# Returning the routed rows by stores and indirect gathers in place of indirect scatters, with one expert unit moved behind the routed tiles

## The chip, the cores and the metric

The kernel runs on one core of a Trainium2 chip. The metric is device time in microseconds (us). The kernel before takes 305.67 us, the median of three runs (305.54 to 306.4).

## What is computed

Two layers of gated cross attention and mixture-of-experts feed-forward act on x of shape (8, 128, 128), with a context of (8, 120, 128):

```python
x = x + tanh(g_xattn[0]) * attention_16_heads(layernorm(x), ctx)
x = x + tanh(g_ffn[0])   * moe0(layernorm(x))   # 8 experts, hidden 256, top 2
x = x + tanh(g_xattn[1]) * attention_1_head(layernorm(x), ctx)
x = x + tanh(g_ffn[1])   * moe1(layernorm(x))
```

The last line is the one that matters here:

```python
out = silu(xf @ Ws1 + bs1) @ Ws2 + bs2          # shared expert
for e in range(8):                              # E = 8 experts, hidden 512
    h = silu(xf @ We1[e] + be1[e]) @ We2[e] + be2[e]
    out = out + w[:, e] * h                     # w is 0 but for each token's top 2
```

## The kernel before, in words

A token is one of 1024 rows of 128 values; half 0 is the batches 0 to 3, half 1 the batches 4 to 7 (HALF = 512 tokens each, HB = 4 batches). One Python list, `schedule`, gives the order of all items; each engine walks it and emits its own part of each item, so the order of the list is the order of every in-order queue. Semaphores join the engines; eight PSUM banks are handed out by a planner in the order of the list.

The last feed-forward treats the halves differently. For half 0 every expert is computed for all tokens, in "units" (3, 0, e), and (3, 0, E) and (3, 1, E) are the shared expert of the two halves. A unit is four chunks "up" (lines 1224 to 1226, three matmuls of 128x512 each, then SiLU on ScalarE, line 785) and four "part" items "down" (line 1251), whose sum VectorE adds to x with the token's weight (line 1146).

For half 1 only the chosen experts are computed. "rank" (lines 1383 and 1012) counts the tokens of each expert and gives each pair of token and choice a slot in the DRAM tensor `xs_hbm`, 512 rows for each expert, cleared at the start by a store of zeros (line 550). GpSimd then scatters the rows in four pairs of indirect DMAs (line 676), each pair behind the landing of the one before (line 674). "tiles" and "pages" (lines 1023 to 1053) work out which pages of 128 rows are filled, for 15 tiles (TILES), and which expert each has. SyncE loads the numbers of experts and pages into registers, issues the w1 weights of the first four tiles (line 573), waits for all scatters (line 574) and loads pages and weights in groups of four tiles (TG), the weights of the next group behind the pages of this one (lines 576 to 581). A row of `xs_hbm` has CW = 130 values: the 128 of the token, its number plus one (0 marks a row of padding), and its second choice plus one.

On TensorE "gT" transposes the pages of a group (line 1401), "upt" multiplies a tile with its w1 (line 1411), ScalarE applies SiLU (line 795), "dnt" multiplies with we2 (line 1418), VectorE copies the result back into the tile's place in `x_rows` (line 1074). VectorE works out in "gT" (lines 1065 to 1072) for each row where its result belongs: row 1 + token for a first choice, HALF further for a second one, a place behind both for padding. GpSimd scatters each tile's results there, into `ys_hbm` (line 685), as each tile is done. Once all 15 have landed, SyncE reads them back with eight plain loads (line 587), and "comb" (line 1075) adds both results of each token to x.

The order of this stage comes from `add_second_units`. For the units ahead of the tiles (`ahead_of_tiles`: the shared expert of half 0 and the experts 0 to AHEAD - 1) it puts one entry of the list `rest` into each gap between two pieces of TensorE's work: two gaps in the first unit, four in each further one. "rank" with the scatters is the 18th entry. Ahead of the last two parts of the last unit stands ("gT", 0). Then come the tiles (`tile_items`; ("gT", 1) stands behind the first two "upt"), then the units `behind_tiles`: (3, 1, E) and the experts from AHEAD on. "comb" stands ahead of the last "down".

Of the kernel before, what the change touches and what calls it, by code (L numbers as in the profile page):

```python
# [7 lines left out]
I32 = mybir.dt.int32  # L8
# [9 lines left out]
def flamingo_kernel(nc: bass.Bass, t, out: bass.AP):  # L18
# [27 lines left out]
    CW = C + 2  # L46
    FREE = 1 + 2 * HALF
# [29 lines left out]
    AHEAD = 7  # L77
# [100 lines left out]
    def with_gaps(items, after):  # L178
# [24 lines left out]
            [("wT", 3, 1), ("bias",)], [("b2", 3, 1)]]  # L203
# [3 lines left out]
    tile_items()  # L207
    add_second_units(behind_tiles, [], None, [])
# [50 lines left out]
    with ExitStack() as ctx:  # L259
# [3 lines left out]
        def sem(name):  # L263
            return ctx.enter_context(nc.semaphore(name))
# [37 lines left out]
        xhat_wide = sb("xhat", [128, B, CW])  # L302
        xhat = xhat_wide[:, :, 0:C]
# [17 lines left out]
        col_rows_all = sb("col_rows", [128, CW])  # L321
        col_rows, zero_rows = col_rows_all[0:ROWS, 0:128], col_rows_all[64:128]
# [78 lines left out]
        targets = sb("targets", [128, TILES], I32)  # L401
        target_f = sb("target_f", [128, TILES])
        second = sb("second", [128, TILES])
        pad_f = sb("pad_f", [128, TILES])
        free_row = sb("free_row", [128, TILES])
# [28 lines left out]
        x_rows_wide = w_kv[:, 0:TILES * CW].rearrange("p (j c) -> p j c", c=CW)  # L434
        x_rows = x_rows_wide[:, :, 0:C]
# [4 lines left out]
        xs_hbm = nc.dram_tensor("xs_hbm", (E * HALF + 128, CW), F32).ap()  # L440
        ys_hbm = nc.dram_tensor("ys_hbm", (FREE + SLOTS, C), F32).ap()
# [43 lines left out]
        xs_landed = [sem(f"xs_landed{j}") for j in range(TILES)]  # L485
        scattered = sem("scattered")
# [7 lines left out]
        targets_ready = sem("targets_ready")  # L494
        returned = sem("returned")
# [25 lines left out]
        def _(sp):  # L521
            def load(dst, src, name):
# [28 lines left out]
                 zero_rows.unsqueeze(1).broadcast_to([64, E * HALF // 64 + 2, CW]), "xs_clear")  # L551
# [24 lines left out]
            for g in range(TGROUPS):  # L576
                for j in group_tiles(g):
                    page = sp.snap(page_regs[j], min_val=0, max_val=E * PAGES)
                    sp.dma_start(x_rows_wide[:, j, :], pages[bass.ds(page, 1), :, :].rearrange("a s c -> (a s) c")) \
# [16 lines left out]
        def _(pool):  # L596
# [29 lines left out]
            for item in schedule:  # L626
# [19 lines left out]
                elif item[0] == "consts":  # L646
# [16 lines left out]
                    for b in range(HB):  # L663
                        nc.gpsimd.iota(xhat_wide[:, HB + b, C:C + 1], [[0, 1]], base=1 + 128 * b, channel_multiplier=1,
                                       allow_small_or_imprecise_dtypes=True).then_inc(tables_ready, 1)
                    nc.gpsimd.iota(free_row[:], [[128, TILES]], base=FREE, channel_multiplier=1,
                                   allow_small_or_imprecise_dtypes=True).then_inc(tables_ready, 1)
                elif item[0] == "scatter":
# [6 lines left out]
                    for k in range(2):  # L675
                        pool.indirect_dma_start(
                            out=xs_hbm, out_offset=bass.IndirectOffsetOnAxis(
                                ap=slots[:, k, i:i + 1].bitcast(U32), axis=0),
                            in_=xhat_wide[:, HB + i, :], in_offset=None).then_inc(scattered, 16)
# [125 lines left out]
        def _(dve):  # L805
# [57 lines left out]
            for item in schedule:  # L863
# [111 lines left out]
                elif kind == "hot":  # L975
# [9 lines left out]
                    if n == 3 and p == 1:  # L985
                        dve.wait_ge(tables_ready, 2 + TILES + PAGES + 1 + HB + 1)
                        link(nc.vector.tensor_scalar(xhat_wide[:, bs, C + 1], top_atf[:, bs, 1], 1.0, None, ALU.add))
# [24 lines left out]
                elif kind == "rank":  # L1012
# [5 lines left out]
                    for k in range(2):  # L1018
                        last = nc.vector.tensor_tensor(slot_k[:, k], hot[:, k, HB:B], slot_of[:], ALU.mult)
                    link(last)  # L1020
                    link(nc.vector.tensor_reduce(slot_f[:], slot_k[:], AX, ALU.add))
                    nc.vector.tensor_copy(slots[:], slot_f[:]).then_inc(slots_ready, 1)
                elif kind == "tiles":

                    key = ("rank",)
                    totals = ps(key)[:, HB * E:(HB + 1) * E]
                    nc.vector.tensor_tensor(more[:], totals.unsqueeze(2).broadcast_to([128, E, PAGES]),
                                            filled[:].unsqueeze(1).broadcast_to([128, E, PAGES]), ALU.is_gt) \
                        .then_inc(read(key), 1)
                    wait_read(dve, key)  # L1030
# [3 lines left out]
                    link(nc.vector.tensor_reduce(start_of[:], lowers[:], AX, ALU.add))  # L1034
                    link(nc.vector.tensor_tensor(
# [4 lines left out]
                elif kind == "pages":  # L1040
                    link(nc.vector.tensor_scalar(skipped[:], tiles_of[:], -1.0, float(PAGES), ALU.mult, ALU.add))
# [6 lines left out]
                    nc.vector.tensor_scalar(page_of[:], page_f[:], float(E * PAGES), None, ALU.min) \  # L1048
# [4 lines left out]
                        .then_inc(tile_hot_ready, 1)  # L1053
                elif kind == "bias":
                    copy_out(item, bias_t[:].rearrange("p c j -> p (c j)"), ps(item)[:, 0:HC1 * TILES])
                elif kind == "gT":
# [399 lines left out]
```

## Time and profile before

| | |
|---|---|
| median of three runs | 305.67 us |
| the profiled execution's own time | 306.4 us |
| its span, from the first to the last instruction | 304.7 us |
| PE busy (matmul) | 279.6 us, 92% |
| DVE busy | 192.5 us, 63% |
| ACT busy | 167.0 us, 55% |
| POOL busy | 96.0 us, 32% |
| mean granted TensorE clock | 0.994 of full |

The engines are PE (TensorE), DVE (VectorE), ACT (ScalarE), POOL (GpSimd) and SP (SyncE, which here only issues DMAs; SPq is its queue). L676 is line 676 of the kernel. A row of the timeline says when an engine began, for how long it was at it, what it did, how often, and, in brackets, how long it was idle before and what released it. The engines wait for one another by semaphores, and the releaser is inferred from these. The chain of waits follows the work that ended last back to the start: it shows which engine set the time at each moment. POOL's spans are rough. Records of a matmul in fp32 are two for each instruction of the program.

### The profile page before, as it was taken

The page shows a single profiled execution, that of the slowest core. Times are in us where ns is not written, and L with a number is a line of the kernel's source. Part 1 is how long each engine was busy: PE and PEld are TensorE (multiplying, and loading weights), DVE is VectorE, ACT ScalarE, POOL GpSimd, SP SyncE. Part 2 cuts the span into 40 slices and gives each one's busy share as a digit, 9 for nine tenths or more (in the row PEclk, how much of TensorE's full clock was granted, in tenths as well). Part 3 has the DMA queues.
Part 4 walks back from the last instruction along what each step waited for, and adds up shares of the span by engine and source line. Part 5 has one row for each costly group of instructions (what it writes and reads, how often), then busy time and mean ns, then how long its engine had stood idle before and what let it go on. Part 6 is the DMA issues. An engine that isn't in the chain of part 4 may idle for free.

```text
span 304.7 us, 6266 instructions
## 1 busy us (share of the span) xinstructions
PE 279.6 (92%) x2157; PEld 240.0 (79%) x2157; DVE 192.5 (63%) x607; ACT 167.0 (55%) x354; POOL 96.0 (32%) x144
## 2 busy tenths in 40 slices
PE   1999988789989989899999899999899999999995
PEld 0577865668878767788888699779689889999985
DVE  2798952688899997346767757655867722432106
ACT  2493346698886766423334564586716722556460
POOL 1167000666883443103006441010101540155510
PEclk9999999799999999999999999999999999999999
DMA  7799950000000000072000000000000145931122
GB/s 183 247 318 273 205 90 2 1 2 4 20 12 2 1 2 0 2 227 88 0 2 0 0 2 1 1 2 0 2 1 2 47 154 156 296 104 39 45 83 73
DMA packets 20526, 20.49 MB, mean 67 GB/s; under 512 B 2097, under 2 KB 15049, under 8 KB 20496
## 3 DMA queue, kind: packets, MB, share of 16 engines
q1 hardware_dynamic: 19088, 18.09, 22.1%
q0 software_dynamic: 1120, 1.88, 2.2%
q8 instruction: 18, 0.29, 0.4%
q10 hardware_dynamic: 288, 0.13, 0.2%
q14 instruction: 12, 0.10, 0.1%
HBM read 15.86 MB, written 4.24 MB: 66 GB/s over the span
## 4 chain that ended last, share of the span: by engine, by line
PE 65%; DVE 19%; POOL 5%; issue 4%; ACT 3%; DMA 2%; SPq 0%; DVEq 0%; ACTq 0%; POOLq 0%
PE bank L1251 10%; PE bank L1430 9%; PE bank L1224 7%; PE bank L1225 6%; PE bank L1226 6%; PE bank L1411 4%; PE bank L1418 4%; DVE xhat_sb L907 4%; PE bank L1209 4%; POOL p_sb L642 3%; DVE sum_sb L844 3%; PE bank L1169 2%; DMA ctx_tok_sb<-in_ctx 2%; PE bank L1180 2%; DVE negmax_sb L833 2%
## 5 line engine op out<-in xcount | busy, mean ns | idle before, releaser
L785 ACT ACTIVATE hT_sb<-bank,cols_sb 128x512 f32<-128x512 f32 x72 | 48.6, 689 | 52.9 <-PE bank L1226 52.4
L642 POOL TENSOR_TENSOR p_sb<-p_sb,recip_sb 128x480 f32<-128x480 f32 x32 | 31.6, 988 | 52.2 <-DVE recip_sb L847 52.2
L1146 DVE SCALAR_TENSOR_TENSOR x_sb<-bank,wts_sb,x_sb 128x128 f32<-128x128 f32 x96 | 27.0, 344 | 26.2 <-PE bank L1430 17.2
L1251 PEld LDWEIGHTS bank<-we_sb,hT_sb 128*128 128x128 f32 x320 | 37.1, 192 | 1.2 <-issue 0.5
L1251 PE MATMUL bank<-we_sb,hT_sb 128*128 128x128 f32 x320 | 38.0, 276 | 0.0
L694 POOL TENSOR_TENSOR rstd_sb<-veps_sb,minus_half_sb 128x4 f32<-128x4 f32 (+1 forms) x11 | 11.0, 998 | 66.8 <-DVE veps_sb L899 66.5
L1430 PE MATMUL bank<-w_sb,hT_sb 128*128 128x128 f32 x256 | 31.5, 276 | 0.0
L1430 PEld LDWEIGHTS bank<-w_sb,hT_sb 128*128 128x128 f32 x256 | 30.4, 192 | 1.2 <-issue 0.4
L1180 PE MATMUL bank<-ident_sb,p_sb 128*120 128x128 f32 x128 | 19.8, 280 | 7.7 <-POOL p_sb L642 7.4
L795 ACT ACTIVATE p_sb<-bank,bias_t_sb 128x128 f32<-128x128 f32 x60 | 17.0, 369 | 16.7 <-PE bank L1411 16.7
L1180 PEld LDWEIGHTS bank<-ident_sb,p_sb 128*120 128x120 f32 x128 | 13.6, 138 | 11.6 <-issue 10.1
L685 POOL DMA_INDIRECT ys_hbm<-w_kv_sb,targets_sb x15 | 14.4, 957 | 26.0 <-DVE w_kv_sb L816 23.2
L844 DVE TENSOR_REDUCE sum_sb<-p_sb 128x4 f32<-128x480 f32 x32 | 20.6, 642 | 0.1
L1169 PE MATMUL bank<-kT_sb,qT_sb 64*128 64x120 f32 x256 | 19.3, 293 | 0.1
L633 POOL TENSOR_TENSOR we_lo_sb<-we_sb,we_hi_sb 128x512 fp32r<-128x512 f32 x9 | 11.3, 1277 | 25.1 <-ACT we_hi_sb L714 25.1
L1169 PEld LDWEIGHTS bank<-kT_sb,qT_sb 64*128 64x128 f32 x256 | 16.4, 196 | 3.5 <-issue 3.5
L753 ACT ACTIVATE p_sb<-bank,negmax_sb 128x120 f32<-128x120 f32 x64 | 17.9, 371 | 1.2 <-DVE negmax_sb L831 1.2
L833 DVE TENSOR_REDUCE negmax_sb<-bank 128x4 f32<-128x480 f32 x16 | 10.4, 648 | 12.3 <-PE bank L1169 12.0
L1224 PE MATMUL bank<-xnT_lo_sb,we_hi_sb 128*128 128x512 f32 x40 | 17.0, 424 | 0.0
L816 DVE COPY w_kv_sb<-bank 128x128 f32<-128x128 f32 x15 | 4.4, 292 | 18.1 <-PE bank L1418 13.6
L1226 PE MATMUL bank<-xnT_hi_sb,we_lo_sb 128*128 128x512 f32 x40 | 15.8, 395 | 0.0
L1225 PE MATMUL bank<-xnT_hi_sb,we_hi_sb 128*128 128x512 f32 x40 | 15.8, 395 | 0.0
(217 smaller groups left out, 610.1 us busy)
## 6 DMA issues: line engine op xcount, KB each, us to landing
xs_hbm<-col_rows_sb SPq DMA_DIRECT2D x1, 2145.0 KB, 17.5
we_sb<-in_L_ffn_We SPq DMA_DIRECT2D x1, 2048.0 KB, 8.8
w_sb<-in_L_ffn_We SPq DMA_DIRECT2D x8, 256.0 KB, 4.1
w_after_sb<-in_L_ffn_We SPq DMA_DIRECT2D x7, 256.0 KB, 3.4
w_kv_sb<-in_L_xattn_w_kv SPq DMA_DIRECT2D x2, 512.0 KB, 6.8
w_sb<-in_L_ffn_w SPq DMA_DIRECT2D x1, 1024.0 KB, 9.7
w_kv_sb<-xs_hbm SPq DMA_DIRECT2D x15, 65.0 KB, 3.1
x_sb<-in_x SPq DMA_DIRECT2D x1, 512.0 KB, 7.2
```

Source lines behind the costliest of these rows:

```text
L642: nc.gpsimd.tensor_tensor(p0[j % 4], p0[j % 4], recip0[:, j % 2, :].unsqueeze(2) .broadcast_to([128, HG, SK]), ALU.mult).then_inc(probs_re ...
L753: last = nc.scalar.activation(p0[i % 4][:, h, :], ps(("s0", i))[:, SK * h:SK * (h + 1)], ACT.Exp, bias=negmax[:, 1, h:h + 1])
L785: nc.scalar.activation(hT[:, u % 2, c, :], ps(item)[:, :], ACT.Relu if n == 1 else ACT.Silu, bias=cols[:, col:col + 1]).then_inc(read(item ...
L844: link(nc.vector.tensor_reduce(sum0[:, j % 2, :], p0[j % 4], AX, ALU.add))
L1146: last = nc.vector.scalar_tensor_tensor(out=x[:, b, :], in0=ps(key)[:, C * i:C * (i + 1)], scalar=w, in1=x[:, b, :], op0=ALU.mult, op1=ALU ...
L1169: last = nc.tensor.matmul(dst[odd][:, SK * j:SK * (j + 1)], qT[r0:r0 + DH, c, 128 * b:128 * (b + 1)], kT[r0:r0 + DH, c, SK * b:SK * (b + 1 ...
L1180: last = nc.tensor.transpose(dst[0:SK, 128 * j:128 * (j + 1)], p0[m % 4][:, j, :], ident[:])
L1224: nc.tensor.matmul(dst, lh[:, cols_l], rl[:, cols_r], start=True, stop=False)
L1225: nc.tensor.matmul(dst, lh[:, cols_l], rh[:, cols_r], start=False, stop=False)
L1226: return nc.tensor.matmul(dst, ll[:, cols_l], rh[:, cols_r], start=False, stop=True)
L1251: last = nc.tensor.matmul(ps(key)[:, C * i:C * (i + 1)], hT[:, unit_at[(n, p, e)] % 2, c, 128 * i:128 * (i + 1)], we2[:, e, c, :], start=( ...
L1430: last = nc.tensor.matmul(dst[:, C * i:C * (i + 1)], hT[:, slot, c, 128 * i:128 * (i + 1)], w2[:, e, c, :], start=(c == 0), stop=(c == chu ...
```

## The change

The rows come back the other way round. VectorE works out, from the same ranks, where in a dense `ys_hbm` (tile after tile, 128 rows each) the two results of each token will lie (`y_slot_of` in "tiles", `pick_slots` in a new item "yslots", the last entry of `rest`). SyncE stores each group's results with one plain store when its tiles are done. GpSimd then gathers with eight indirect DMAs, in four pairs (new item "gather", which stands right behind the tiles), each pair behind the landing of the one before. The extra columns of a row go, so that rows of `xs_hbm` have 128 values (512 bytes) in place of 130 (520), and with them the operations that filled and read these. AHEAD goes from 7 to 6, so that expert 6's unit of half 0 is computed behind the tiles: three units there in place of two.

```diff
-    AHEAD = 7
+    AHEAD = 6
     ahead_of_tiles = [(3, 0, E)] + [(3, 0, e) for e in range(AHEAD)]
     behind_tiles = [(3, 1, E)] + [(3, 0, e) for e in range(AHEAD, E)]
...
-            [("wT", 3, 1), ("bias",)], [("b2", 3, 1)]]
+            [("wT", 3, 1), ("bias",)], [("b2", 3, 1)], [("yslots",)]]
     rest = add_second_units(ahead_of_tiles, rest, units[unit_at[ahead_of_tiles[0]] - 1], [("gT", 0)])
...
     tile_items()
+    schedule.append(("gather",))
     add_second_units(behind_tiles, [], None, [])
...
-        xhat_wide = sb("xhat", [128, B, CW])
-        xhat = xhat_wide[:, :, 0:C]
+        xhat = sb("xhat", [128, B, C])
...
-        xs_hbm = nc.dram_tensor("xs_hbm", (E * HALF + 128, CW), F32).ap()
-        ys_hbm = nc.dram_tensor("ys_hbm", (FREE + SLOTS, C), F32).ap()
+        xs_hbm = nc.dram_tensor("xs_hbm", (E * HALF, C), F32).ap()
+        ys_hbm = nc.dram_tensor("ys_hbm", (SLOTS, C), F32).ap()
...
-            sp.wait_ge(returned, 16 * TILES)
-            for i in range(HB):
-                for k in range(2):
-                    at = HALF * k + 1 + 128 * i
-                    sp.dma_start(y_of[:, k, i, :], ys_hbm[at:at + 128, :]).then_inc(gathered[i], 16)
+            for g in range(TGROUPS):
+                js = group_tiles(g)
+                wait_read(sp, ("dnt", js.stop - 1))
+                wait_read(sp, ("dnt", js.stop - 2))
+                sp.dma_start(ys_hbm[128 * js.start:128 * js.stop, :].rearrange("(j s) c -> s j c", s=128),
+                             x_rows[:, js.start:js.stop, :]).then_inc(ys_stored, 16)
...
-                    for b in range(HB):
-                        nc.gpsimd.iota(xhat_wide[:, HB + b, C:C + 1], [[0, 1]], base=1 + 128 * b, channel_multiplier=1,
-                                       allow_small_or_imprecise_dtypes=True).then_inc(tables_ready, 1)
-                    nc.gpsimd.iota(free_row[:], [[128, TILES]], base=FREE, channel_multiplier=1,
-                                   allow_small_or_imprecise_dtypes=True).then_inc(tables_ready, 1)
...
-                elif item[0] == "dnt":
-
-                    j = item[1]
-                    pool.wait_ge(targets_ready, j // TG + 1)
-                    wait_read(pool, item)
-                    pool.indirect_dma_start(
-                        out=ys_hbm, out_offset=bass.IndirectOffsetOnAxis(
-                            ap=targets[:, j:j + 1].bitcast(U32), axis=0),
-                        in_=x_rows[:, j, :], in_offset=None).then_inc(returned, 16)
+                elif item[0] == "gather":
+                    pool.wait_ge(y_slots_ready, 1)
+                    pool.wait_ge(ys_stored, 16 * TGROUPS)
+                    for i in range(HB):
+                        if i:
+                            pool.wait_ge(gathered[i - 1], 16 * 2)
+                        for k in range(2):
+                            pool.indirect_dma_start(
+                                out=y_of[:, k, i, :], out_offset=None, in_=ys_hbm,
+                                in_offset=bass.IndirectOffsetOnAxis(
+                                    ap=y_slots[:, k, i:i + 1].bitcast(U32), axis=0)).then_inc(gathered[i], 16)
...
+            def pick_slots(of, dst, signal):
+
+                for k in range(2):
+                    last = nc.vector.tensor_tensor(slot_k[:, k], hot[:, k, HB:B], of[:], ALU.mult)
+                link(last)
+                link(nc.vector.tensor_reduce(slot_f[:], slot_k[:], AX, ALU.add))
+                nc.vector.tensor_copy(dst, slot_f[:]).then_inc(signal, 1)
...
-                        link(nc.vector.tensor_scalar(xhat_wide[:, bs, C + 1], top_atf[:, bs, 1], 1.0, None, ALU.add))
...
+                    nc.vector.scalar_tensor_tensor(
+                        out=y_slot_of[:], in0=start_of[:].unsqueeze(1).broadcast_to([128, HB, E]), scalar=128.0,
+                        in1=ranks, op0=ALU.mult, op1=ALU.add).then_inc(read(key), 1)
...
+                elif kind == "yslots":
+                    pick_slots(y_slot_of, y_slots[:], y_slots_ready)
...
                     copy_out(item, xsT[:, g % 2, 0:128 * len(js)], ps(item)[:, 0:128 * len(js)])
-                    at = slice(js.start, js.stop)
-                    for j in js:
-                        dve.wait_ge(xs_landed[j], 16)
-                    nc.vector.scalar_tensor_tensor(out=pad_f[:, at], in0=x_rows_wide[:, at, C], scalar=0.0,
-                                                   in1=free_row[:, at], op0=ALU.is_equal, op1=ALU.mult)
-                    link(nc.vector.scalar_tensor_tensor(out=second[:, at], in0=x_rows_wide[:, at, C + 1], scalar=-1.0,
-                                                        in1=tile_ef[:, at], op0=ALU.add, op1=ALU.is_equal))
-                    link(nc.vector.scalar_tensor_tensor(out=target_f[:, at], in0=second[:, at], scalar=float(HALF),
-                                                        in1=x_rows_wide[:, at, C], op0=ALU.mult, op1=ALU.add))
-                    nc.vector.tensor_tensor(targets[:, at], target_f[:, at], pad_f[:, at], ALU.add) \
-                        .then_inc(targets_ready, 1)
```

The bank of ("rank",) is released by the new operation in "tiles", four operations later than before. The clearing store of `xs_hbm` has 4096 rows of 128 values in place of 4224 of 130.

## Rows read from the trace of the kernel before

**Rows 1.** The page's part 1: busy time, share and instruction count of each engine.

```profile
PE 279.6 (92%) x2157; PEld 240.0 (79%) x2157; DVE 192.5 (63%) x607; ACT 167.0 (55%) x354; POOL 96.0 (32%) x144
```

**Rows 2.** Chain of waits, in order of time: start us, us, engine and line.

```profile
252.46 5.36 PE bank L1251 x48
...
258.25 1.79 PE bank L1251 x16
260.04 1.79 PE bank L1411 x16
261.82 0.44 PE bank L1401 x4
```

**Rows 3.** Timeline of SyncE's queue: start us, us, what is issued.

```profile
242.08 1.97 SPq L570 DMA_DIRECT2D w_sb<-in_L_ffn_We  x4
...
252.56 1.90 SPq L579 DMA_DIRECT2D w_kv_sb<-xs_hbm  x4
...
261.43 1.90 SPq L579 DMA_DIRECT2D w_kv_sb<-xs_hbm  x4
```

**Rows 4.** Line L579, the first page group: issue times and time to landing.

```profile
L579 SPq DMA_DIRECT2D w_kv_sb<-xs_hbm x4: 332/333/333, 252.6 to 254.1; - x4
...
DMA to landing us min/median/max: 1.8/1.8/1.9
```

**Rows 5.** Line L579, the last load of the second page group.

```profile
L579 SPq DMA_DIRECT2D w_kv_sb<-xs_hbm x1: 337/337/337, 258.8 to 258.8; - x1
...
DMA to landing us min/median/max: 3.1/3.1/3.1
```

**Rows 6.** Timeline of POOL at the row scatters: start, us, line, idle before.

```profile
235.22 1.10 POOL L676 DMA_INDIRECT xs_hbm<-xhat_sb,slots_sb  x1 [14.40 <-DVE slots_sb L1022]
...
243.02 0.96 POOL L676 DMA_INDIRECT xs_hbm<-xhat_sb,slots_sb  x1 [1.59 <-DMA xs_hbm<-xhat_sb,slots_sb]
...
248.61 0.96 POOL L676 DMA_INDIRECT xs_hbm<-xhat_sb,slots_sb  x1 [3.38 <-DMA xs_hbm<-xhat_sb,slots_sb]
249.87 0.96 POOL L676 DMA_INDIRECT xs_hbm<-xhat_sb,slots_sb  x1 [0.30 <-issue]
```

**Rows 7.** Chain of waits behind the routed tiles.

```profile
288.42 0.24 PE bank L1224
...
294.03 3.58 PE bank L1251 x32
```

**Rows 8.** Timeline of DVE, POOL and SyncE's queue in the last 17 us.

```profile
288.46 0.29 DVE L816 COPY w_kv_sb<-bank 128x128 f32<-128x128 f32 x1 [0.60 <-PE bank L1418]
...
290.25 0.95 POOL L685 DMA_INDIRECT ys_hbm<-w_kv_sb,targets_sb  x1 [0.30 <-issue]
...
292.50 3.66 SPq L587 DMA_DIRECT2D w_q_sb<-ys_hbm  x8
...
297.64 1.13 DVE L1146 SCALAR_TENSOR_TENSOR x_sb<-bank,tanhs_sb,x_sb 128x128 f32<-128x128 f32 x4 [8.89 <-PE bank L1251]
298.80 2.69 DVE L1080 SCALAR_TENSOR_TENSOR x_sb<-w_q_sb,comb_w_sb,x_sb 128x128 f32<-128x128 f32 x8
...
301.40 1.12 DVE L1146 SCALAR_TENSOR_TENSOR x_sb<-bank,wts_sb,x_sb 128x128 f32<-128x128 f32 x4
```

**Rows 9.** Timeline of DVE at the first page group's targets.

```profile
258.96 0.15 DVE L1065 SCALAR_TENSOR_TENSOR pad_f_sb<-w_kv_sb,free_row_sb 128x4 f32<-128x4 f32 x1
```

**Rows 10.** DMA issues by line: count, KB each, median us to landing.

```profile
w_sb<-in_L_ffn_We SPq DMA_DIRECT2D x8, 256.0 KB, 4.1
...
w_q_sb<-ys_hbm SPq DMA_DIRECT2D x8, 64.0 KB, 1.9
...
out<-x_sb SPq DMA_DIRECT2D x6, 64.0 KB, 1.5
```

**Rows 11.** Windows: stretch, length, busy of PE, PEld, DVE, ACT, POOL, PEclk, DMA.

```profile
54.00:56.50 2.50, 1.20 (x10) 0.85 (x10) 2.43 (x5) 2.19 (x7) 1.43 (x2) 1.00 0.00 0
56.50:60.10 3.60, 3.60 (x33) 3.23 (x32) 1.49 (x5) 2.47 (x8) 2.61 (x3) 0.53 0.01 2
```

More of the change, by code:

```diff
@@ L45, in flamingo_kernel @@
     RING = 3
-    CW = C + 2
-    FREE = 1 + 2 * HALF
     def group_tiles(g):
@@ L320, in flamingo_kernel @@
         ROWS = ROW_G + 5
-        col_rows_all = sb("col_rows", [128, CW])
-        col_rows, zero_rows = col_rows_all[0:ROWS, 0:128], col_rows_all[64:128]
+        col_rows_all = sb("col_rows", [128, 128])
+        col_rows, zero_rows = col_rows_all[0:ROWS], col_rows_all[64:128]
         cols = sb("cols", [128, ROWS])
@@ L400, in flamingo_kernel @@
         slots = sb("slots", [128, 2, HB], I32)
[L401 to L405, printed above, removed]
+        y_slots = sb("y_slots", [128, 2, HB], I32)
+        y_slot_of = sb("y_slot_of", [128, HB, E])
         skipped = sb("skipped", [128, E])
@@ L432, in w1_tile @@
             return w1_after[:, HID1 * (j - 2 * per):HID1 * (j - 2 * per + 1)]
-        x_rows_wide = w_kv[:, 0:TILES * CW].rearrange("p (j c) -> p j c", c=CW)
-        x_rows = x_rows_wide[:, :, 0:C]
+        x_rows = w_kv[:, 0:TILES * C].rearrange("p (j c) -> p j c", c=C)
         y_of = w_q[:, :].rearrange("p (k b c) -> p k b c", k=2, c=C)
@@ L485, in flamingo_kernel @@
         xs_landed = [sem(f"xs_landed{j}") for j in range(TILES)]
+        ys_stored = sem("ys_stored")
         scattered = sem("scattered")
@@ L493, in flamingo_kernel @@
         slots_ready = sem("slots_ready")
-        targets_ready = sem("targets_ready")
-        returned = sem("returned")
+        y_slots_ready = sem("y_slots_ready")
         def split_cols(name, i):
@@ L550, in _ @@
             load(xs_hbm.rearrange("(j s) c -> s j c", s=64),
-                 zero_rows.unsqueeze(1).broadcast_to([64, E * HALF // 64 + 2, CW]), "xs_clear")
+                 zero_rows.unsqueeze(1).broadcast_to([64, E * HALF // 64, C]), "xs_clear")
             wait_full(sp, ("s0", STEPS - 1))
@@ L577, in _ @@
                 for j in group_tiles(g):
-                    page = sp.snap(page_regs[j], min_val=0, max_val=E * PAGES)
-                    sp.dma_start(x_rows_wide[:, j, :], pages[bass.ds(page, 1), :, :].rearrange("a s c -> (a s) c")) \
+                    page = sp.snap(page_regs[j], min_val=0, max_val=E * PAGES - 1)
+                    sp.dma_start(x_rows[:, j, :], pages[bass.ds(page, 1), :, :].rearrange("a s c -> (a s) c")) \
                         .then_inc(xs_landed[j], 16)
                 load_w1(range(TG * (g + 1), min(TG * (g + 2), TILES)))
-            sp.wait_ge(returned, 16 * TILES)
-            for i in range(HB):
-                for k in range(2):
-                    at = HALF * k + 1 + 128 * i
-                    sp.dma_start(y_of[:, k, i, :], ys_hbm[at:at + 128, :]).then_inc(gathered[i], 16)
+            for g in range(TGROUPS):
[4 more added lines that the diff above has]
+                             x_rows[:, js.start:js.stop, :]).then_inc(ys_stored, 16)
             for i, b in enumerate([*range(HB, B), *range(0, HB, 2)]):
@@ L985, in _ @@
                     if n == 3 and p == 1:
-                        dve.wait_ge(tables_ready, 2 + TILES + PAGES + 1 + HB + 1)
-                        link(nc.vector.tensor_scalar(xhat_wide[:, bs, C + 1], top_atf[:, bs, 1], 1.0, None, ALU.add))
+                        dve.wait_ge(tables_ready, 2 + TILES + PAGES + 1)
                         nc.vector.tensor_tensor(sel[:, 0:HB, :], hot[:, 0, bs], hot[:, 1, bs], ALU.add) \
@@ L1017, in _ @@
                         in1=ps(item)[:, 0:HB * E].rearrange("p (b e) -> p b e", e=E), op0=ALU.mult, op1=ALU.add))
[L1018 to L1022, printed above, removed]
+                    pick_slots(slot_of, slots[:], slots_ready)
                 elif kind == "tiles":
                     key = ("rank",)
+                    ranks = ps(key)[:, 0:HB * E].rearrange("p (b e) -> p b e", e=E)
                     totals = ps(key)[:, HB * E:(HB + 1) * E]
[L1027 to L1030, printed above, removed]
+                    link(nc.vector.tensor_tensor(more[:], totals.unsqueeze(2).broadcast_to([128, E, PAGES]),
+                                                 filled[:].unsqueeze(1).broadcast_to([128, E, PAGES]), ALU.is_gt))
                     link(nc.vector.tensor_reduce(tiles_of[:], more[:], AX, ALU.add))
@@ L1040, in _ @@
                 elif kind == "pages":
+                    key = ("rank",)
                     link(nc.vector.tensor_scalar(skipped[:], tiles_of[:], -1.0, float(PAGES), ALU.mult, ALU.add))
@@ L1047, in _ @@
                     dve.wait_ge(tile_e_map, 1)
-                    nc.vector.tensor_scalar(page_of[:], page_f[:], float(E * PAGES), None, ALU.min) \
+                    nc.vector.tensor_scalar(page_of[:], page_f[:], float(E * PAGES - 1), None, ALU.min) \
                         .then_inc(tile_e_ready, 1)
@@ L1053, in _ @@
                         .then_inc(tile_hot_ready, 1)
+                    wait_read(dve, key)
+                elif kind == "yslots":
+                    pick_slots(y_slot_of, y_slots[:], y_slots_ready)
                 elif kind == "bias":
```

2 lines of the change are left out of this document (1 added, 1 removed).

## The prediction, made before the changed kernel was run

> **What bounds the kernel now.** The page's first part comes first: PE is busy 92% of the span, DVE 63% and POOL 32% [rows 1]. So this is a PE-bound program, and an edit matters where it makes PE wait or lengthens what follows PE's last work. The chain of waits says where. Around the start of the routed tiles it is PE without a break: 48 matmul records of line 1251 from 252.46 for 5.36 us, then the first page group's transposes (line 1401), at 258.25 the last two parts of the unit ahead, at 260.04 the first two tiles' matmuls (line 1411), and at 261.82 the transposes of the second page group [rows 2]. The reader is to see that the transposes at 257.8 and 261.8 are the two places where PE needs rows that a DMA brought.
>
> So the next question is how early those rows were there. SyncE's queue issues the first four w1 loads at 242.08, and the first page group at 252.56 [rows 3]. Those four loads go out from 252.6 to 254.1 and land in 1.8 to 1.9 us: the last is there at 254.1 + 1.8 = 255.9 [rows 4], 1.9 us before PE's transposes at 257.8. The last load of the second group goes out at 258.8 and lands 3.1 us later, at 261.9 [rows 5], where PE reached line 1401 at 261.82: slack nought. This is the finding on which the forecast rests. Both stand behind the scatters, which POOL runs in four pairs from 235.22, each pair waiting for the landing of the one before. A quiet pair costs 0.96 + 0.30 + 0.95 + 1.6 = 3.8 us; the third takes 248.61 - 243.02 = 5.6 us, with 3.38 us of waiting instead of 1.6, while the four w1 loads are under way; the last issue ends at 249.87 + 0.96 = 250.8, and SyncE goes on at 252.56 [rows 3, 6].
>
> Behind the tiles PE runs two units. Two "up" stages take 294.03 - 288.42 = 5.61 us, so 2.81 each, and the 32 records of one "down" 3.58 [rows 7]: one unit is 6.4 us of PE. The end itself is DVE's: it takes up the shared unit's sum at 297.64, the combination at 298.80 for 2.69 us, the last unit's sum at 301.40, ending 302.5, and some 2.2 us of output store follow [rows 8]. The loads of the returned rows went out from 292.50 and were no limit: the combination follows its predecessor directly.
>
> **The change, part by part.** *AHEAD from 7 to 6.* One unit (3, 0, 6) moves from before the tiles to behind them. PE's total work stays, so the edit costs nothing if, and only if, the tiles can start 6.4 us sooner. Nothing ahead of the scatters moves: "rank" stays in the 18th gap between PE's pieces, in the fifth unit ahead, since the list of work put into the gaps is unchanged up to there; and it now has 25 entries for 26 gaps, so none spills over. The scatters therefore still start at 235.2 and SyncE still issues pages at 252.6. PE would reach the first transposes at 257.8 - 6.4 = 251.4, but finds the first page at 252.6 + 1.8 = 254.4 and the fourth at 255.9. It stands 3.0 us, does a transpose every half microsecond, and is through at about 256.1. Then 1.8 us of parts and 1.8 us for two tiles [rows 2] bring it to 259.7 at the second group, which lands at 261.9 as before. Second stand: 2.2 us. From there on both kernels run alike. So all 6.4 us are lost to the two stands, and the unit behind the tiles is paid in full: +6.4 us. The third group has room: it goes out from 261.43 to 263.3 [rows 3], is in by 267.4 even at 4.1 us, and PE has four tiles of 1.8 us to do before it.
>
> *Scatter back replaced by group stores and indirect gathers.* Before, 15 indirect scatters run beside the tiles and eight plain loads bring the rows. After, SyncE stores four groups, the last of three tiles (192 KB) once DVE has copied the last tile out, at 288.46 + 0.29 = 288.75 [rows 8]; then POOL gathers in four pairs, each waiting for the one before. The trace has neither this store nor an indirect gather, so both are bounded. The store: at least the 1.5 us of a 64 KB output store [rows 10], at most the 4.1 us of a 256 KB load with three more in flight; I take 2.5, nearer to the quiet one, since no load traffic is left. Stored at 291.25. A gather pair: at least 3.5 us, a quiet scatter pair with the 1.3 us that SyncE waited for the last scatter back (from 291.20 to 292.50) in the place of 1.6; at most the 5.6 us of the disturbed pair [rows 6, 8]. I take the quiet 3.8 us, though reads might add a little (1.9 us for a 64 KB load, 1.5 for a store). The last pair lands at 291.25 + 15.2 = 306.5. It is wanted when the combination comes to its fourth pair: DVE starts the sum ahead of it at 297.64 + 6.4 = 304.0, the combination at 305.2, and three of its four pairs take 2.0: 307.2. So the gathers hide, by 0.7 us only, and all of that cover is the third unit behind the tiles: with two units they would be 5.7 us late. Least sum of both terms: last landing at 304.3; greatest: 315.3.
>
> *The small edits.* Four target operations a group leave DVE, 16 of the 0.15 us kind [rows 9], with their waits for pages; one on the second choice goes too. In come one operation in "tiles" and four in "yslots", 0.75 us by the same row. DVE sits idle 8.89 us ahead of its last stage [rows 8] and runs behind PE beside the tiles, so I count nought; uncovered, the 17 out and 5 in were a gain of 1.8 us. The new operation in "tiles" delays the page numbers by 0.2 us: the w1 loads go 0.2 later, which can pass to the third scatter pair: 0 to +0.2. The rank bank is read out four short operations later and refilled six fills on; nought, 0.6 us if that were tight. The five iotas leave POOL, which is idle two thirds of the span [rows 1]; nought, at most five times its 0.96 us if it were the path there. The 15 scatters' 0.96 us leave POOL beside the tiles, where nothing waits for it; SyncE's stores take their place in the queue behind all loads, with only the outputs queued behind them, which wait for the combination anyway. POOL's gather waits have nothing behind them.
>
> *Rows of 512 in place of 520 bytes.* Four scatter pairs and 15 loads carry 1.5% less. The last scatter back, of 512-byte rows, released its waiter 1.3 us after POOL's issue ended; the last row scatter, of 520-byte rows, 1.7 us after [rows 3, 6, 8]. Bounds: 0 to 0.4 us a pair, 1.6 in all; but what the first pairs gain, the third loses against the w1 loads, whose times don't move. I take nought, as two waits of one place each are thin. The Trainium skill ("DMA: Bandwidth & Descriptors", how a descriptor splits into AXI transactions) says that a transfer not starting on a 256-byte boundary fetches from the boundary below and spends beats on bytes it does not use; an aligned 512-byte row is free of that. By the rule the sum would go toward the 1.6 us of gain; the trace's 1.3 against 1.7 us leans that way without showing it for a whole chain.
>
> **Sum.** The profiled execution took 306.4 us with a span of 304.7, the highest of the three runs, 0.7 over the median of 305.67. Span after: 304.7 + 6.4 = 311.1; that execution 312.8; set against the median, 305.67 + 6.4 = 312.1 us.
>
> **The rivals.** *The gathers come late.* For it: slack of 0.7 against two prices that no row holds; against: the third unit covers 6.4 us. The extra is four times what a pair takes over 3.8, plus what the store takes over 2.5, minus 0.7. With pairs of 4.5 us: 2.1 more, 314.2 us; both upper ends give 8.1 more, 320.
>
> *PE's clock falls.* PE stands 3.0 us, then 2.2. In this trace the clock read 0.53 of full from 56.50 to 60.10, right behind 2.50 us in which PE was busy for 1.20 only [rows 11]; at 1.2 GHz for 3.6 us the loss is up to 3.6 x 0.47 = 1.7 us. A fall at the first stand is eaten by the 2.2 us at the second, so it costs nothing; one at the second stand hits tiles without slack: 312.1 + 1.7 = 313.8. The Trainium skill ("TensorE: Matmul & The Clock Gate", why this matters for your kernels) warns against idle gaps between bursts of matmuls, as they bring the half clock back. By the rule this rival's price applies wherever the second stand brings it.
>
> *Shorter rows hasten the scatters*: 1.6 us off, 310.5.
>
> *Not slower.* The chain from the slots to the second page group shrinks by the full 6.4 us; then PE never stands, its total is the same and the time stays 305.7. From that point only does the edit cost nothing; each microsecond short costs one. All that I find to shed is the third pair's excess (1.8), the page loads' excess over 1.8 us (1.3) and the 1.6 above: 4.7 us, which still leaves +1.7.
>
> **How the numbers follow.** Forecast (both stands as computed, gathers hidden) 0.55; gathers late 0.18; clock 0.12; shorter rows 0.10; not slower 0.05. The range takes in shorter rows with a little more at the low end (310.0) and late gathers at 4.8 us a pair at the high one (315.4). What this measurement can tell from no change is about 0.3%, 0.9 us: faster 0.02, same 0.03, slower 0.95.
>
> **What would show it.** Right: PE idle at line 1401 twice, about 3 and 2 us, released by DMA; SyncE's pages at 252.6 as before; three units of 6.4 us behind the tiles; DVE's combination following its predecessor without a gap. A gap before the combination's fourth pair, with POOL's pairs over 4 us, is the first rival; a stretch at half clock behind 262 the second; pages going out before 251 the third. The forecast is wrong if PE reaches the tiles' second group well before 261.9, for then the moved unit was paid back in part.

## The result

The changed kernel takes 313.9 us (median of five runs, 312.86 to 314.07) against 305.67 us before: the medians differ by 8.2 us. The ratio, from all runs on record, is 1.0238 (7.3 us), with a 95% interval of 1.0209 to 1.0266. It is slower by 2.4%, and the time lies in the forecast range (310.0 to 315.4), 1.8 us above the forecast of 312.1 by the medians and 0.8 by the ratio.

| | forecast for the profiled execution | measured |
|---|---|---|
| its own time, and its span | 312.8, 311.1 us | 313.03, 311.3 us |
| pages go out from | 252.6 | 252.28 |
| first and fourth page transposed | 254.4, 255.9 | 254.16, 255.81 |
| second group transposed | 261.9 | 261.18 |
| SyncE's last store issued, POOL's first gather begun | 288.8, 291.3 | 288.0, 290.86 |
| gather pairs | 3.8 us each | 4.57, 4.10, 3.99, then 3.84 to the landing |
| last pair landed, wanted at | 306.5, 307.2 | 307.36, 306.5 |

This is TensorE's part of the timeline around the page groups (start, us, line; in brackets the idle time and its releaser). It answers to [rows 2].

```profile
254.16 0.30 PE L1391 MATMUL bank<-ident_sb,w_kv_sb 128*128 128x128 f32 x1 [2.01 <-DMA w_kv_sb<-xs_hbm]
254.65 0.33 PE L1391 MATMUL bank<-ident_sb,w_kv_sb 128*128 128x128 f32 x1 [0.19 <-DMA w_kv_sb<-xs_hbm]
255.24 0.33 PE L1391 MATMUL bank<-ident_sb,w_kv_sb 128*128 128x128 f32 x1 [0.26 <-DMA w_kv_sb<-xs_hbm]
255.81 0.43 PE L1391 MATMUL bank<-ident_sb,w_kv_sb 128*128 128x128 f32 x1 [0.25 <-DMA w_kv_sb<-xs_hbm]
256.04 3.52 PE L1241 MATMUL bank<-we_sb,hT_sb 128*128 128x128 f32 x16
259.39 1.95 PE L1401 MATMUL bank<-pT_sb,w_sb 128*128 128x128 f32 x16
261.18 0.60 PE L1391 MATMUL bank<-ident_sb,w_kv_sb 128*128 128x128 f32 x4
```

The reader is to see two things. TensorE stands 2.7 us in all (2.01 + 0.19 + 0.26 + 0.25) for the first four pages, each time released by a page's load. And the 16 records of the last two parts take 3.52 us, where the same 16 took 1.95 in the timeline before. The windows of the same kernel say why (stretch, length, busy time of PE, PEld, DVE, ACT, POOL, then PEclk, DMA share and GB/s), as [rows 11] did of before:

```profile
252.10:256.00 3.90, 1.20 (x5) 0.60 (x5) 0.00 (x0) 0.00 (x0) 0.00 (x0) 0.99 0.39 83
256.00:258.00 2.00, 2.00 (x11) 2.00 (x11) 0.69 (x1) 0.00 (x0) 0.00 (x0) 0.50 0.97 323
258.00:259.40 1.40, 1.40 (x9) 1.40 (x9) 0.00 (x0) 0.00 (x0) 0.00 (x0) 0.53 0.94 287
259.40:261.20 1.80, 1.80 (x19) 1.80 (x18) 1.13 (x4) 0.65 (x3) 0.00 (x0) 1.00 0.93 245
```

The granted clock was 0.50 to 0.53 of full, 1.2 GHz, from 256.0 to 259.4, right behind the stand. So TensorE reached the second page group at 261.18 by its own slow work. The last load of that group, now landing in 2.7 us where [rows 5] had 3.1, was there at 258.5 + 2.7 = 261.2: the second stand is not seen, because the fallen clock used up its time.

At the other end the gathers set the time. These are VectorE's rows, which answer to [rows 8], and behind them the first issue of each of POOL's pairs, from POOL's timeline:

```profile
296.89 1.13 DVE L1136 SCALAR_TENSOR_TENSOR x_sb<-bank,tanhs_sb,x_sb 128x128 f32<-128x128 f32 x4 [8.88 <-PE bank L1241]
303.33 1.13 DVE L1136 SCALAR_TENSOR_TENSOR x_sb<-bank,wts_sb,x_sb 128x128 f32<-128x128 f32 x4 [5.31 <-PE bank L1241]
304.49 2.04 DVE L1070 SCALAR_TENSOR_TENSOR x_sb<-w_q_sb,comb_w_sb,x_sb 128x128 f32<-128x128 f32 x6
307.38 0.74 DVE L1070 SCALAR_TENSOR_TENSOR x_sb<-w_q_sb,comb_w_sb,x_sb 128x128 f32<-128x128 f32 x2 [0.85 <-DMA w_q_sb<-ys_hbm,y_slots_sb]
308.04 1.12 DVE L1136 SCALAR_TENSOR_TENSOR x_sb<-bank,wts_sb,x_sb 128x128 f32<-128x128 f32 x4
```

```profile
290.86 0.99 POOL L677 DMA_INDIRECT w_q_sb<-ys_hbm,y_slots_sb  x1 [40.02 <-DMA ys_hbm<-w_kv_sb]
295.43 0.94 POOL L677 DMA_INDIRECT w_q_sb<-ys_hbm,y_slots_sb  x1 [2.32 <-DMA w_q_sb<-ys_hbm,y_slots_sb]
299.53 0.94 POOL L677 DMA_INDIRECT w_q_sb<-ys_hbm,y_slots_sb  x1 [1.90 <-DMA w_q_sb<-ys_hbm,y_slots_sb]
303.52 0.94 POOL L677 DMA_INDIRECT w_q_sb<-ys_hbm,y_slots_sb  x1 [1.80 <-DMA w_q_sb<-ys_hbm,y_slots_sb]
```

The combination waits 0.85 us for its fourth pair, with a third unit behind the tiles; the two sums at 296.89 and 303.33 are 6.44 us apart, the price of that unit.

The profiled execution agrees with the sum to 0.2 us, partly by luck. From POOL's first scatter to the end of the span it was 69.5 us before (304.7 - 235.2) and is 75.4 us now (311.3 - 235.9): +5.9, not +6.4. The other 0.7 us lie ahead of the scatters, where the profiles of one code differ too: the first scatter began between 233.8 and 236.3 in all of them.

The +5.9 has another build-up than the forecast. These are POOL's first scatter and SyncE's first page group in the changed kernel, from the timelines:

```profile
235.94 1.11 POOL L666 DMA_INDIRECT xs_hbm<-xhat_sb,slots_sb  x1 [14.37 <-DVE slots_sb L821]
252.28 1.90 SPq L573 DMA_DIRECT2D w_kv_sb<-xs_hbm  x4
```

The stretch between them is 16.3 us, where it was 17.3 before (252.56 - 235.22): the pages went out 1.0 us sooner after the first scatter, and the clock time of 252.28 agrees with the forecast only because the scatters had begun 0.7 us later. The second group was there 25.3 us after the first scatter (261.2 - 235.9), before 26.7 (261.9 - 235.2): 1.4 us sooner, 1.0 by the chain and 0.4 by the quicker load. So the front paid back 1.4 of the moved unit's 6.4 us, and the late fourth gather pair cost 0.85: 6.4 - 1.4 + 0.85 = 5.9. By the prediction's own sign (TensorE at the second group well before 261.9), a part was paid back. Why the chain was shorter is open: with AHEAD = 6 and the pauses kept, six profiles have 16.3 to 17.1 us for this stretch, with AHEAD = 7 three have 17.3 to 17.8.

### The profile page after: what moved, and what is told of

It reads as the page before. It is cut to its first block, busy times and chain, and to the rows that moved or that the text cites. A ratio compares the mean times of both kernels' runs of the same rounds, so it can differ in the third digit from the quotient of the medians.

```text
span 311.3 us, 6221 instructions
## 1 busy us (share of the span) xinstructions
PE 282.0 (91%) x2157; PEld 241.7 (78%) x2157; DVE 191.5 (62%) x595; ACT 167.3 (54%) x354; POOL 88.9 (29%) x132
## 4 chain that ended last, share of the span: by engine, by line
PE 51%; DVE 20%; DMA 9%; POOL 8%; issue 6%; ACT 3%; SPq 1%; POOLq 0%; DVEq 0%; ACTq 0%
PE bank L1420 9%; PE bank L1241 5%; PE bank L1214 5%; DVE xhat_sb L907 4%; PE bank L1401 4%; PE bank L1408 4%; PE bank L1216 4%; PE bank L1215 4%; PE bank L1199 3%; DMA xs_hbm<-xhat_sb,slots_sb 3%; POOL p_sb L637 3%; DVE sum_sb L844 3%; DMA w_q_sb<-ys_hbm,y_slots_sb 3%; PE bank L1159 2%; DMA ctx_tok_sb<-in_ctx 2%
## 5 line engine op out<-in xcount | busy, mean ns | idle before, releaser
L1241 PEld LDWEIGHTS bank<-we_sb,hT_sb 128*128 128x128 f32 x320 | 38.8, 199 | 1.3 <-issue 0.5
L1241 PE MATMUL bank<-we_sb,hT_sb 128*128 128x128 f32 x320 | 39.5, 283 | 0.0
L677 POOL DMA_INDIRECT w_q_sb<-ys_hbm,y_slots_sb x8 | 7.6, 950 | 47.3 <-DMA ys_hbm<-w_kv_sb 40.0
## 6 DMA issues: line engine op xcount, KB each, us to landing
w_sb<-in_L_ffn_We SPq DMA_DIRECT2D x8, 256.0 KB, 3.1
w_after_sb<-in_L_ffn_We SPq DMA_DIRECT2D x7, 256.0 KB, 3.9
ys_hbm<-w_kv_sb SPq DMA_DIRECT2D x3, 256.0 KB, 2.3
```

The source lines that it names most:

```text
L1241: last = nc.tensor.matmul(ps(key)[:, C * i:C * (i + 1)], hT[:, unit_at[(n, p, e)] % 2, c, 128 * i:128 * (i + 1)], we2[:, e, c, :], start=( ...
```

## The experiments

The theory: the moved unit is paid in full, since the end of the scatter chain, not TensorE, says when tiles can start (+6.4), and the gathers need that third unit as cover. The rivals: the way back alone costs the time; the fallen clock costs a part; the moved unit costs whatever the pages do.

| kernel | median us | ratio to before, 95% interval |
|---|---|---|
| e1, before with AHEAD = 6 | 311.62 | 1.0199 (1.0174 to 1.0223) |
| e2, changed with AHEAD = 7 | 313.19 | 1.0226 (1.0203 to 1.0250) |
| e3, changed, stands filled | 312.02 | 1.0200 (1.0173 to 1.0226) |
| e4, changed, two gather pairs in flight | 313.05 | 1.0233 (1.0210 to 1.0255) |
| e5, changed again | 313.44 | 1.0252 (1.0228 to 1.0275) |
| e6, changed, two scatter pairs in flight | 313.51 | 1.0256 (1.0231 to 1.0281) |
| e7, before, two scatter pairs in flight | 312.59 | 1.0227 (1.0202 to 1.0251) |
| e8, e1 with two scatter pairs in flight | 312.93 | 1.0218 (1.0193 to 1.0243) |
| e9, changed, half of the scatters | 307.03 | 1.0034 (1.0017 to 1.0051) |
| e10, e1 with one pause in the scatters | 309.89 | 1.0141 (1.0115 to 1.0167) |
| e12, e3 again | 312.66 | 1.0221 (1.0191 to 1.0251) |
| e13, before, combination earlier | 305.51 | 0.9994 (0.9971 to 1.0016) |

### The move alone, and the way back alone

e1 is one line of the kernel before, `AHEAD = 6`.

> The kernel before with AHEAD = 6 and nothing else: the moved unit alone. Theory (TensorE stands at the first pages, and the unit is paid in full behind the tiles): +6.4 us, about 312, with a stand of about 3 us at the first page group; the combination follows its predecessor without a gap, since the scatters back run beside the tiles, so it comes out 0.5 to 1.5 us under the changed kernel. Rival (the new way back, not the move, costs the time): within 1 us of the kernel before, 305 to 307.

Measured: +6.1 us by the ratio, so the move alone gives most of the loss. Its trace has the stand (TensorE's timeline):

```profile
253.50 0.30 PE L1401 MATMUL bank<-ident_sb,w_kv_sb 128*128 128x128 f32 x1 [2.17 <-DMA w_kv_sb<-xs_hbm]
254.04 0.78 PE L1401 MATMUL bank<-ident_sb,w_kv_sb 128*128 128x128 f32 x2 [0.24 <-DMA w_kv_sb<-xs_hbm]
255.08 0.33 PE L1401 MATMUL bank<-ident_sb,w_kv_sb 128*128 128x128 f32 x1 [0.26 <-DMA w_kv_sb<-xs_hbm]
255.25 1.95 PE L1251 MATMUL bank<-we_sb,hT_sb 128*128 128x128 f32 x16
257.03 1.95 PE L1411 MATMUL bank<-pT_sb,w_sb 128*128 128x128 f32 x16
259.80 0.94 PE L1401 MATMUL bank<-ident_sb,w_kv_sb 128*128 128x128 f32 x4 [0.82 <-DMA w_kv_sb<-xs_hbm]
```

Here the clock stayed up (16 records in 1.95 us), and the second stand shows: 0.82 us, and 0.94 us for four transposes that take 0.60 when nothing holds them. The combination followed its predecessor without a gap. That is the forecast's mechanism, with a second stand of 1.2 in place of 2.2 us, as the second group landed sooner (257.8 + 2.6). In this profile the unit was not paid in full: its span is 4.9 us over that of the kernel before (309.6 against 304.7), 1.4 us less than a unit's price, as above. The five runs of e1 were longer the lower their mean granted clock: 311.32 us at 0.994 (the profiled one), 311.60 and 311.62 at 0.988 and 0.989, 312.48 and 312.49 at 0.984. So the +6.1 of the ratio has a cost of the clock in it that the profiled run didn't have.

e2 is the changed kernel with `AHEAD = 7`.

> The changed kernel with AHEAD = 7: the way back alone, with two units behind the tiles. Theory: TensorE doesn't stand and the tiles end as before, but the last gather pair lands about 307.5 to 308.5 where the combination wants it at 300.8, so the time is again about 312 to 313.5, now with a gap of some 6 us before the combination's fourth pair. Rival (gathers are hidden anyway, the move alone costs): 305 to 307.

Measured: the same time as with AHEAD = 6, by the other cause. VectorE's timeline:

```profile
298.80 0.74 DVE L1070 SCALAR_TENSOR_TENSOR x_sb<-w_q_sb,comb_w_sb,x_sb 128x128 f32<-128x128 f32 x2
300.78 0.74 DVE L1070 SCALAR_TENSOR_TENSOR x_sb<-w_q_sb,comb_w_sb,x_sb 128x128 f32<-128x128 f32 x2 [1.24 <-DMA w_q_sb<-ys_hbm,y_slots_sb]
304.79 0.74 DVE L1070 SCALAR_TENSOR_TENSOR x_sb<-w_q_sb,comb_w_sb,x_sb 128x128 f32<-128x128 f32 x2 [3.27 <-DMA w_q_sb<-ys_hbm,y_slots_sb]
308.86 0.74 DVE L1070 SCALAR_TENSOR_TENSOR x_sb<-w_q_sb,comb_w_sb,x_sb 128x128 f32<-128x128 f32 x2 [3.33 <-DMA w_q_sb<-ys_hbm,y_slots_sb]
```

The last pair comes 8 us after the combination could have used it at 300.8. So either half of the change costs 6 to 7 us alone, and together they cost hardly more: the third unit is paid either as a stand before or as a wait behind.

### Half of the scatters

The changed kernel with the second half of the chain left out:

```diff
                 elif item[0] == "scatter":
                     i = item[1]
+                    if i >= 2:
+                        continue
```

(and SyncE waits for two pairs).

> The changed kernel with the last two of the four scatter pairs left out: half of the rows of the routed tiles stay zero; all other work, the page loads and all matmuls are done. POOL keeps its pause between the two pairs that are left. Theory (the end of the scatter chain, and nothing else, makes TensorE stand): the pages go out about 245 to 246, TensorE stands at neither group, the clock stays up there, and the moved unit is paid back: 306 to 307.5. Rival (the moved unit costs behind the tiles in any case): 311 or more.

Measured: 307.03 us, 1.0034 of before. The pages went out from 243.86, and TensorE reached both groups without a wait:

```profile
250.77 0.60 PE L1393 MATMUL bank<-ident_sb,w_kv_sb 128*128 128x128 f32 x4
251.20 1.95 PE L1243 MATMUL bank<-we_sb,hT_sb 128*128 128x128 f32 x16
252.99 1.95 PE L1403 MATMUL bank<-pT_sb,w_sb 128*128 128x128 f32 x16
254.78 0.60 PE L1393 MATMUL bank<-ident_sb,w_kv_sb 128*128 128x128 f32 x4
```

With the same three units behind the tiles, 6.2 to 6.7 us are back, by the ratios. This shows the cause: the unit costs nothing once the pages are early. (Two scatter pairs fewer also take traffic away; e10 below shortens the chain with full work.) What stays, 0.3%, has the gathers' lateness in it: 1.57 us ahead of the fourth pair in this trace.

### The clock

e3 and e12 are the same code: before the transposes of the first two groups stand idle matmuls.

```diff
                     g = item[1]
+                    for _ in range((12, 6, 0, 0)[g]):
+                        nc.tensor.matmul(dst[:, :], xnT_hi[:, 0:128], xnT_hi[:, 0:512], start=True, stop=True)
```

> The changed kernel with 12 idle matmuls of 128x512 ahead of the first page group's transposes and 6 ahead of the second's; their results are overwritten, so no work of the kernel is left out. They fill the two stands of TensorE. If the lower clock after the stand is what puts the median of the changed kernel 1.5 us over the sum of its terms: 311.5 to 312.5 with the granted clock at 0.99, and less spread between runs. Rival (the clock costs nothing, since the second stand absorbs it; the excess is in the gathers): no change against the changed kernel, 313 to 314.

> The changed kernel once more, so that the following ones have it beside them on one chip: 312.5 to 314.

> The changed kernel with TensorE's two stands filled by idle matmuls, once more, on the chip of this call. If the fallen clock is worth some 1.4 us in the median: again 312 against the 313.4 to 313.9 of the changed kernel. If the first result was chance: 313 or more.

Measured: 1.0200 and 1.0221 with the stands filled, 1.0238 and 1.0252 without. In both profiles the clock stayed up in the tiles' stage, and the 16 records took 1.95 us. The means differ by 0.35%, about 1 us; each filled result's interval reaches into that of the first result of the changed kernel, and e3's ends just under that of e5 (1.0226 against 1.0228). All runs together speak for it. The 12 filled ones average 312.2 us, with mean granted clocks of 0.987 to 1.0, the 24 of the changed kernel 313.2, with 0.980 to 0.989. Within the changed kernel's first 19, the seven with 0.984 or less average 313.9 us, the five with 0.988 or more 312.6.

The profiles show where it can come in. In the result's profile the slow stretch ended as the second group landed, and cost nothing. In e5, the same code, it lasted longer (TensorE's timeline):

```profile
254.30 3.62 PE L1241 MATMUL bank<-we_sb,hT_sb 128*128 128x128 f32 x16
257.71 2.52 PE L1401 MATMUL bank<-pT_sb,w_sb 128*128 128x128 f32 x16
260.07 0.60 PE L1391 MATMUL bank<-ident_sb,w_kv_sb 128*128 128x128 f32 x4
```

The second group's last load was there at 256.7 + 2.6 = 259.3, 0.8 us before TensorE came. In e4, which has the same code up to the gathers, the two stretches took 3.62 and 2.78 us, the load was there at 257.9 + 2.4 = 260.3, and TensorE came at 261.39, 1.1 us later. So a fall of the clock at the first stand costs what is left of it when the second group has landed: 0, 0.8 and 1.1 us in three profiles.

### More in flight

e4 lets gather pair i wait for pair i - 2; e6, e7 and e8 do the same to the scatter pairs, each with its own semaphore:

```diff
-                    else:
-                        pool.wait_ge(scattered, 16 * 2 * i)
+                    elif i >= 2:
+                        pool.wait_ge(scattered[i - 2], 16 * 2)
```

> The changed kernel with two gather pairs in flight: pair i waits for pair i - 2. Theory (gathers are late by 0.9 us in the profile, by more in other runs): the last pair lands some 5 us sooner, the gap before the combination's fourth pair closes, 0.9 us or more off: about 312.3. Rival (clock is the excess): 0.0 to 0.9 off at most, spread as before.

> The changed kernel with two scatter pairs in flight: pair i waits for pair i - 2, each pair with its own semaphore. Theory (TensorE's stands come from the chain of scatters): the pages go out about 5 to 6 us sooner (near 247), TensorE stands at neither page group, the clock doesn't fall there, and the moved unit is paid back: 305.7 plus the gathers' lateness of 0.9 or so, now measured against tiles that end 6 us sooner with everything behind them: 306 to 307.5. Rival one (the pages' loads, not the scatters, bound the second group): half of it comes back, 309 to 310. Rival two (POOL's issues without a pause hold up other engines, as with the gathers two at a time, where ScalarE and VectorE stood 8 us with nothing recorded to wait for): a new stand of VectorE or ScalarE between 236 and 247 and little gain, 310 to 313.

> The kernel before with two scatter pairs in flight. Theory (there TensorE has no stand to lose, as the pages are in time): the pages land sooner and the time stays within 0.5 us of the kernel before. Rival (POOL's issues without a pause hold up other engines): slower by 1 us or more.

> The kernel before with AHEAD = 6 and two scatter pairs in flight, the plain scatter back kept. Theory: the move costs nothing once the pages are early: within 0.7 us of the kernel before, 305.2 to 306.4. Rival (the moved unit costs behind the tiles in any case, by VectorE's last stage or by ScalarE): 308 or more.

Measured: none gains, and the kernel before, which had no stand to lose, becomes 2.3% slower. The waits of e7 in this stretch (engine, line, releaser: us in total, times, longest):

```profile
DVE x_sb L1147 <- PE bank L1252: 10.0, 2, 5.2
ACT hT_sb L786 <- PE bank L1227: 7.9, 2, 5.7
ACT L786 <- remote: 7.6, 1, 7.6
DVE x_sb L1147 <- remote: 5.1, 1, 5.1
PEld bank L1323 <- ACT hT_sb L786: 4.4, 1, 4.4
PE bank L1323 <- ACT hT_sb L786: 4.0, 1, 4.0
```

Two waits have a releaser that is none of the core's recorded ones ("remote"): ScalarE 7.6 us, VectorE 5.1 us, and TensorE, which needs a bank read by ScalarE, 4.0 us. POOL issued the eight indirect DMAs from 233.85 to 243.86 with pauses of 0.30 us only; ScalarE went on at 245.37. e6 and e8 have the same (7.62 and 7.64 us on ScalarE, each time going on 1.5 us after POOL's last issue ended), and e4 at the gathers (ScalarE 8.30 us). In e6 the pages did go out 5 us sooner, at 247.29, and the stand was there all the same, with another releaser. Behind ScalarE's stand the clock fell too: the 48 records that take 5.52 us in the kernel before took 7.26 in e6 and 7.73 in e8. So shortening the chain in this way gains nothing, and the rival on POOL's issues, which e4 had brought up, held.

e10 keeps one pause: four issues, the wait for their landing, four issues, on e1.

> The kernel before with AHEAD = 6 and one pause of POOL in the scatters in place of three: four issues, the wait for their landing, four issues; full work. If ScalarE's and VectorE's stand comes only with eight issues without a pause: pages out near 248, TensorE's first stand gone and at most 2.4 us left at the second, 306 to 308.5. If four issues on end are enough for it: VectorE or ScalarE stand for 4 to 8 us with no recorded releaser, and it comes out at 310 or more.

Measured: 309.89 us, between the two cases named. POOL's rows:

```profile
238.84 0.96 POOL L677 DMA_INDIRECT xs_hbm<-xhat_sb,slots_sb  x1 [0.30 <-issue]
241.48 0.96 POOL L677 DMA_INDIRECT xs_hbm<-xhat_sb,slots_sb  x1 [1.69 <-DMA xs_hbm<-xhat_sb,slots_sb]
...
245.27 0.96 POOL L677 DMA_INDIRECT xs_hbm<-xhat_sb,slots_sb  x1 [0.30 <-issue]
```

No engine waited for "remote" here. The pages went out from 248.17, the transposes waited 0.39 + 0.33 + 0.69 us, and the span was 307.1 where e1 has 309.6. Less chain, less stand, less time: this too is the theory, with full work. It is the best version with the third unit behind the tiles, and still slower than the kernel before.

### VectorE's last stage

e13 puts the combination ahead of the shared expert's sum in the kernel before (`schedule.insert(schedule.index(("down", 3, 1, E)), ("comb",))`; the outputs of half 1 then wait for that sum).

> The kernel before with the combination ahead of the shared expert's sum in VectorE's order, in the 8.89 us that VectorE is idle there; the outputs of half 1 then wait for that sum. In the kernel before, VectorE's last stage (1.13 + 2.69 + 1.12 us from 297.64) ends 1.3 us behind TensorE. Theory (VectorE bounds the end): the plain loads land from 294.9 to 298, the combination ends near 298.7, the two sums follow, and the last one ends 0.6 us sooner, at TensorE's end: 305.1 to 305.6, at the edge of what can be told. Rival (the loads land later than that): no change, 305.7 to 306.3.

Measured: 0.9994, no difference that can be told. The combination did run in the idle time, from 294.69 to 298.31, and the last sum ended at 302.2 in place of 302.5. Of these 0.3 us, 0.2 lie in scatters that began earlier in this profile (235.00 against 235.22), so about 0.1 of the hoped 0.6 was gained; TensorE now waited 0.23 us for a bank that VectorE reads. No version here beats the kernel before beyond its interval.

## Why the prediction was right, point by point

- *The pages' slack decides.* Right, and shown from both sides: e1 alone brings the loss, e9 takes it away. The three units cost 6.4 us each, as forecast.
- *All 6.4 us are lost to the two stands.* Too much for most profiles. The tiles' matmuls behind the second group began 27.2 us after the first scatter before; now it is 25.7 in the result's profile and 25.8 in e1, so that 5.0 of the 6.4 us are lost, 26.6 in e5 (5.9 lost) and 27.3 in e4 (all lost), the two with the longer fall of the clock. The step that missed is that SyncE issues pages as before: in the result's profile the chain was 1.0 us shorter, and the second group's last load 0.4 us quicker. TensorE waited 2.0 us for the first page and 2.7 for all four, where the forecast had 3.0 for the first alone.
- *The second stand, 2.2 us.* Mis-sized, and in the profile displaced: 1.2 us in e1; in the result's profile the clock ate it, which the prediction had said of a fall at the first stand. That such a fall costs nothing did not hold in e5 and e4: with a second stand of 1.2 us in place of 2.2 there was less to hide it, and 0.8 and 1.1 us came through. The Trainium skill's warning of idle gaps between bursts of matmuls ("TensorE: Matmul & The Clock Gate", why this matters for your kernels) came true in the first stand; the trace agrees, with 0.50 to 0.53 from 256.0 to 259.4. e1's profile stood nearly as long and kept its clock, so a stand doesn't always bring it.
- *Gathers hidden by 0.7 us.* This step missed: they were late by 0.85 in the profile, the first rival, though with another build-up than it had. The pairs took 4.57, 4.10 and 3.99 in place of 3.8: a gather's landing released POOL 1.8 to 2.3 us after its issue ended, where a scatter's took 1.6. The store was quicker than assumed (2.03 in place of 2.5), but 0.74 us lie between POOL's release and its first gather, a term that the sum didn't have. With two units (e2), where the store took 3.20 us, the lateness was 8 us; the prediction's figure was 5.7.
- *Shorter rows.* Nought was the right value. POOL waited 1.53 and 1.54 us at the quiet pairs with 512-byte rows (changed kernel, e2 to e5) against 1.58 to 1.60 with 520 (before, e1): 0.05 us a pair, not 0.4. The 1.3 against 1.7 us that leaned toward the rule on aligned descriptors was not the row: from the last row scatter's end to its pages SyncE took 1.44 us with 512-byte rows in the changed kernel and 2.30 in e2, and 1.50 with 520 in e1. The rule's direction fits; its worth here is about 0.2 us over four pairs.
- *The small edits at nothing.* No trace contradicts it, none was tried alone.
- *The size.* The forecast had 6.4, the ratio says 7.3 and the medians 8.2. That the number came close is partly luck: the front cost 1.4 us less than forecast, and the gathers (0.85 in the profile) and the clock (about 1 us between filled and unfilled runs), both forecast at nothing, made up for it. Taken together that is 6.4 - 1.4 + 0.85 + 1 = 6.9, an estimate from these runs; the rest isn't settled, as the timed runs show their mean clock but not where it fell.

## What to carry to other kernels

Independent work moved across a dependent stage is free only as long as the stage's data beats it there: read the landing of the last load that the stage waits for, of the second group as well as of the first, against the time at which the engine arrives. A chain of DMAs that wait for one another's landing has a length of its own (16.3 to 17.8 us here, wherever the work beside it stood); when it moves from beside the work to behind it, count its links with the release at both ends. And a cover of 0.7 us against terms that no row holds is no cover. When a time in the profile agrees with a forecast, count it from a common event too: a later start had hidden a shorter chain here.

## What the runs showed of the hardware that was not expected

Beside eight indirect DMAs that POOL issued over 10 us with pauses of 0.3 us, ScalarE stood for 7.6 us (e6, e7, e8; in the kernel before it is idle there for 2.05) and VectorE for 5.1 to 5.9 us, with no recorded releaser, both over soon after POOL's last issue; this is how ScalarE's row looks in e8:

```profile
247.77 1.28 ACT L786 ACT_TABLE_LOAD   x1 [7.64 <-remote]
```

Four on end, then 1.7 us of pause (e10), or pairs with pauses of 1.5 us (all others), did not. That they wait for something that shares a path with POOL's issues is a guess; what it is stays open. It means that the pauses, which look like waste in the chain of scatters, could not all be taken out here.
